# Attention scores from 64-row operands of one head each, instead of 128-row products against zero-padded query copies

**Trace summary.** The page is one execution under the profiler, slowest core; times in us unless marked ns, Lnnn a source line. Parts: engine busy times, 40 slices in busy tenths (PEclk is TensorE's granted clock), DMA queues, the critical chain, the costliest instruction groups (busy, mean ns, idle before and its releaser), DMA issues.

```text
span 1653.7 us, 29475 instructions; the slowest of 8 cores (1602.2 to 1653.7 us)
## 1 busy us (share of the span) xinstructions
PE 1385.8 (84%) x10961; PEld 794.1 (48%) x10961; DVE 554.9 (34%) x937; ACT 541.7 (33%) x710; POOL 496.7 (30%) x542
## 2 busy tenths in 40 slices
PE   1999868999995887957999706999899799979996
PEld 0555323444443443423334305667676567657675
DVE  2453556852236665334343530111111111101111
ACT  0334423221235666647788401111111111111111
POOL 2223001373110121111020243455454344434441
PEclk9999979999999999989999857999999999989998
DMA  9999998999999999999686794235637832962783
GB/s 194 228 109 107 115 116 102 201 169 116 161 111 109 112 167 133 101 101 148 65 127 205 136 144 141 46 59 138 163 59 245 242 57 44 314 186 47 234 240 75
DMA packets 87975, 230.13 MB, mean 139 GB/s; under 512 B 24288, under 2 KB 25312, under 8 KB 83488
## 3 DMA queue, kind: packets, MB, share of 16 engines
q0 software_dynamic: 75024, 172.67, 66.6%
q1 hardware_dynamic: 12816, 55.58, 13.5%
HBM read 520.43 MB, written 109.61 MB: 381 GB/s over the span
## 4 chain that ended last, share of the span: by engine, by line
PE 72%; DMA 9%; DVE 7%; issue 6%; ACT 4%; another core or an unknown queue 1%; POOL 1%; DVEq 0%; ACTq 0%; POOLq 0%
PE PSQ L556 15%; PE PO L572 15%; PE PSQ L433 7%; PE PO L450 5%; PE PSQ L300 3%; PE PSQ L388 3%; PE PSQ L291 3%; PE PSQ L367 3%; PE PO L468 2%; ACT N L1059 2%; PE PSQ L340 2%; DMA N<-aWv 2%; DMA accT<-wb,N 2%; DMA N<-wb,N 2%; PE PSQ L384 2%
## 5 line engine op out<-in xcount | busy, mean ns | idle before, releaser
L1059 ACT ACTIVATE N<-PSQ 128x1024 bf16<-128x1024 f32 (+1 forms) x320 | 276.1, 894 | 130.0 <-PE PSQ L436 62.9
L1096 ACT ACTIVATE N<-PSQ 128x512 bf16<-128x512 f32 x156 | 93.0, 597 | 527.9 <-PE PSQ L556 364.1
L433 PE MATMUL PSQ<-PTb,N 128*128 128x512 bf16 (+3 forms) x640 | 180.9, 353 | 68.5 <-ACT N L1059 37.1
L450 PE MATMUL PO<-N,accT 128*128 128x512 bf16 (+3 forms) x640 | 173.4, 353 | 0.1
L572 PE MATMUL PO<-accT,N 128*128 128x512 bf16 x640 | 148.0, 384 | 13.5 <-DMA accT<-wb,N 7.5
L556 PE MATMUL PSQ<-WSb,accT 128*128 128x128 bf16 x2560 | 152.5, 223 | 7.7 <-issue 5.4
L556 PE MATMUL PSQ<-WSb,N 128*128 128x128 bf16 x2432 | 147.1, 223 | 10.9 <-issue 6.7
L556 PEld LDWEIGHTS PSQ<-WSb,accT 128*128 128x128 bf16 x2560 | 149.5, 100 | 13.8 <-issue 9.3
L960 DVE COPY WSb<-PO 128x1024 bf16<-128x1024 bf16 x39 | 27.0, 692 | 371.6 <-remote 221.6
L556 PEld LDWEIGHTS PSQ<-WSb,N 128*128 128x128 bf16 x2432 | 142.4, 100 | 18.7 <-issue 14.4
L572 PE MATMUL PO<-N 128*128 128x512 bf16 x608 | 139.1, 379 | 9.5 <-issue 5.9
(11 more groups left out here) (240 smaller groups left out, 1854.0 us busy)
## 6 DMA issues: line engine op xcount, KB each, us to landing
wb<-w POOLq DMA_DIRECT2D x16, 2048.0 KB, 67.7
wb<-w POOLq DMA_DIRECT2D x8, 4096.0 KB, 72.8
accT<-x SPq DMA_DIRECT2D x16, 512.0 KB, 23.4
yd<-accT SPq DMA_DIRECT2D x16, 512.0 KB, 11.9
A<-yd SPq DMA_DIRECT2D x16, 512.0 KB, 16.7
out<-A SPq DMA_DIRECT2D x16, 512.0 KB, 16.2
accT<-wb SPq DMA_DIRECT2D x1, 4096.0 KB, 16.0
N<-wb SPq DMA_DIRECT2D x1, 4096.0 KB, 29.9
```

The costliest lines, as they stand in the source:

```text
L433: ins = pe.matmul(out=bank[:, off:512], lhsT=N1v[:, p, kc * 128:(kc + 1) * 128], rhs=QP[p % 2][:, o * 512 + off:(o + 1) * 512], start=True ...
L450: ins = pe.matmul(out=PO[pi % 2][:, o * 512 + off:(o + 1) * 512], lhsT=accB[:, p * 3072 + kc * 192 + o * 64:p * 3072 + kc * 192 + o * 64 + ...
L1059: a.activation(out=PT[n % NP].rearrange("p (o n) -> p o n", o=2)[:, :, off:512], in_=PSQ[:, (n % 2) * 1024:(n % 2) * 1024 + 1024].rearrang ...
L1096: a.activation(out=hidT[i % 2][:, n * 512:(n + 1) * 512], in_=QB[n], func=AF.Silu).then_inc(sm["a_silu"], 1)
```

**Timings so far.**

- device time, median of 3 runs: 1661.35 us (1644.91 to 1758.4)
- the profiled execution: 1655.28 us; span of its slowest core 1653.7 us
- busy over the span: TensorE, weight loads: 1385.8 us, 794.1 us
- busy over the span: VectorE, ScalarE, GpSimd: 554.9 us, 541.7 us, 496.7 us
- score products (line 433): 640 matmuls, 180.9 us busy
- products with the values (line 450): 640 matmuls, 173.4 us busy
- exponentials (line 1059): 320, 276.1 us busy
- from the first to the last score product: 490.5 to 915.9 us

**Task.**

```python
q = (h @ Wq).reshape(B, S, HEADS, hd)
c = h @ Wdkv
k = (c @ Wuk).reshape(B, S, HEADS, hd)
v = (c @ Wuv).reshape(B, S, HEADS, hd)
scores = jnp.einsum('bqhd,bkhd->bhqk', q, k) / jnp.sqrt(jnp.asarray(hd, h.dtype))
causal = jnp.tril(jnp.ones((S, S), bool))
scores = jnp.where(causal, scores, jnp.asarray(-1000000000.0, h.dtype))
a = jax.nn.softmax(scores, axis=-1)
out = jnp.einsum('bhqk,bkhd->bqhd', a, v).reshape(B, S, D)
return out @ Wo
```

**Patch.** The score product takes the 64 partitions of one head from the keys and from the queries directly. The padded copies, their buffers, their semaphore and the zeroing of the buffers go.

```diff
             if n >= 2:
 
                 pe.wait_ge(sm["a_exp"], n - 1)
-            if kc == 0:
-                pe.wait_ge(sm["v_qp"], 8 * g + p + 1)
             for o in range(2):
                 bank = PSQ[:, (n % 2) * 1024 + o * 512:(n % 2) * 1024 + (o + 1) * 512]
-                ins = pe.matmul(out=bank[:, off:512], lhsT=N1v[:, p, kc * 128:(kc + 1) * 128],
-                                rhs=QP[p % 2][:, o * 512 + off:(o + 1) * 512], start=True, stop=(kc < 4 * g))
+                ins = pe.matmul(out=bank[:, off:512], lhsT=N1v[64 * o:64 * o + 64, p, kc * 128:(kc + 1) * 128],
+                                rhs=N2q[64 * o:64 * o + 64, p, g * 512 + off:(g + 1) * 512], start=True,
+                                stop=(kc < 4 * g))
                 if kc >= 4 * g:
                     ins = pe.matmul(out=bank[:, off:off + 128], lhsT=idn, rhs=neg, start=False, stop=True)
             ins.then_inc(sm["t_sc"], 1)
...
-        def pad_queries(pi):
-            qg, p = pi // 8, pi % 8
-            if pi >= 2:
-                q2, p2 = (pi - 2) // 8, (pi - 2) % 8
-                v.wait_ge(sm["t_sc"], steps_before(q2, p2) + 4 * q2 + 4)
-            v.tensor_copy(out=QP[p % 2][0:64, 0:512], in_=N2q[0:64, p, qg * 512:(qg + 1) * 512])
-            v.tensor_copy(out=QP[p % 2][64:128, 512:1024], in_=N2q[64:128, p, qg * 512:(qg + 1) * 512]).then_inc(sm["v_qp"], 1)
...
-        v.wait_ge(sm["g_vone"], 3)
-        v.wait_ge(sm["a_pj"], 24)
-        v.wait_ge(sm["v_pj"], 24)
-        pad_queries(0)
-        pad_queries(1)
         for g in range(4):
             for p in range(8):
                 pi = 8 * g + p
                 if pi > 0:
                     pair_out((pi - 1) // 8, (pi - 1) % 8)
-                    if pi + 1 < 32:
-                        pad_queries(pi + 1)
...
-        g.wait_ge(sm["t_rb"], 32)
-        g.memset(PTb, 0.0).then_inc(sm["g_vone"], 1)
```

More of the change, by code:

```diff
@@ L40 @@
     "v_pj", "v_on", "v_orc", "v_or", "v_ti", "v_ln2", "v_y", "v_z", "v_logit", "v_rt", "v_oh", "v_gd", "v_pos", "v_tab",
-    "v_ev", "v_ysc", "v_qp", "v_sg",
+    "v_ev", "v_ysc", "v_sg",
     "a_r", "a_kexp", "a_v", "a_qexp", "a_den", "a_norm", "a_pj", "a_exp", "a_ss", "a_row", "a_z", "a_gx", "a_silu",
@@ L150, in build @@
     PT = [N3[:, 8192 + i * 1024:8192 + (i + 1) * 1024] for i in range(NP)]
-    QP = [PTb[:, 0:1024], PTb[:, 1024:2048]]
     OF = N3[:, 0:8192].bitcast(F32).rearrange("p (j n) -> p j n", n=512)
```

**Estimate beforehand.** The prediction saw no one engine bounding the causal attention throughout: ScalarE in the last windows, TensorE's program order with tail work, VectorE in group 0. It summed 1661 - 9 - 20 + 12 to 1620 to 1645, took 1644 us, range 1605 to 1710.

**Outcome.** The edit cost 2.0% of the run time.

The changed kernel takes 1682.91 us (median of 4 runs, 1672.88 to 1697.71) beside 1654.05 us of the kernel before: ratio 1.0196, 95% interval 1.0101 to 1.0292. It is slower; whether by more than 2% the interval leaves open. Ratios here leave out executions in which the chip disturbed the cores of one die; medians of small samples can hold such executions.

A forecast was written before the change was run, and what follows sets the result against it.

The forecast's parts named there:

- The wait on the copies: Causal attention: the wait on padded copies, 11.3 us in 8 waits, goes; part returns as exponential waits, 9 us off.
- The gain of two heads at once: Steps off the diagonal: both heads' score products run at once, 0.21 us in each of 192, half counted, 20 us off.
- The price of a border: Between 64- and 128-row products: early weight load lost, 0.04 us at each of 896 borders, 36 us in all.
- The rival that the prediction itself gave for a slower kernel: TensorE pipeline empties at 896 borders, 0.17 us each, 152 us, about half on path: some 1710 us; with milder forms 0.28.
- The share on the path: Causal attention: a third of the 36 us for borders between 64 and 128 rows lengthens the kernel, 12 us on.

**Why the prediction was wrong.**

The forecast was 1644 us (1661 - 9 - 20 + 12), faster than before by about 1%; the kernel takes 1682.91 us beside 1654.05, ratio 1.0196. The main cause of the measured outcome is the order of 64-row and 128-row products on the diagonal: each 128-row mask stands between the two heads' 64-row products. With only that order changed, both products ahead of both masks, the kernel went to 0.9939 of the kernel before (interval 0.9892 to 0.9986). The order costs in two ways: products start late, and in the first group of queries the clock stays low.

The wait on the copies was sized right. The prediction took 9 us for it; with the copies removed and 128-row products kept (of both heads at once, so that the scores are not those of the attention), the first group of queries took 29.6 us where the kernel before took 39.1, and the other groups moved by less than 5 us each.

The gain of two heads at once was the first step that failed. The prediction said that each of the 192 steps off the diagonal would give up to 0.21 us and that half of it, 20 us, would reach the end. The two products do run at once (0.39 us for both, 0.59 before), but the next product starts late at each border, that is, wherever a product follows one of other height, here on both sides of the pair: where no exponential holds it back a step takes 0.87 us, and four 128-row products take 0.86. Where ScalarE's exponentials set the pace, steps took 0.92 us before and 0.91 after. With 64 rows off the diagonal alone, the three groups that have such steps took 379.5 us together, and 380.0 before: no gain that stands out of the scatter between cores.

The price of a border was the second. The prediction put it at 0.04 us, the lag of a product behind its weight load, read from a place without a border, on the path in a third of 896 cases, 12 us in all. The trace shows 0.10 to 0.12 us: the next product starts 0.32 us after a 512-column product of other height, and 0.21 to 0.22 after one of its own. The rival that the prediction itself gave for a slower kernel, a pipeline that empties at every border at 0.17 us, was near in mechanism and a little high in price. The Trainium skill, TensorEngine Tiling (Array Packing), Key Properties, says that changing the tiling mode drains TensorE; the trace agrees in part, with these 0.10 to 0.12 us: the next product starts 0.32 us after one whose record lasts 0.39, so 0.07 us still overlap by the records, where 0.17 did before.

The share on the path was the third. The prediction took a third everywhere, so some 0.05 us for the four borders of a diagonal step. A full-width diagonal step went from 0.98 to 1.39 us, and back to 0.98 with the masks behind both products, which leaves two borders and lets the two heads' products run at once. In the second group, with four of eight steps of a pair on the diagonal, the 0.41 us over 32 steps are 13 of the 14.4 us lost, an estimate, so there nearly all is on the path. The group kept its loss (104.2 us, 90.8 before) when the first group alone was given the better order.

The clock was left out altogether, and in the first group it is the larger part. There every step is on the diagonal, and TensorE ran at the granted clock 0.50, the 1.2 GHz level, for nearly the whole group, where it had been 1.00 in most of it; the group took 54.0 us instead of 39.1, although the copies' wait was gone. With one more 128-row product a step, thrown away, five cores were at or near 1.00 from 500 us on and took 41.9 to 44.2 us, and the three that stayed longer at the lower level took 57.2 to 63.8. Taking off 32 added products at 0.22 us, 7 us, the group would stand at about 35 us at the higher clock, an estimate: of the 24 us over the kernel without copies, some 5 are borders and some 19 the clock. What lowers the clock was not isolated. On the core that the rows show it falls in both orders as the group begins (0.53 from 490 to 500 us, and 0.66 with the better order); with the better order it is back at 1.00 from 500 to 520 us, in the changed kernel it is 0.50 from 500 to 530 us and 0.69 from 530 to 560. That the borders keep it down is argued, not shown.

In the last two groups the same diagonal steps cost about the same on TensorE, but the groups moved by -0.9 and +3.5 us, with 10 to 25 us between cores. How much of the loss is hidden there stays open.

**What to carry to other kernels.**

Products of different height on TensorE are cheap only in runs of the same height: count the borders of a step and price each from the trace, and put what shares a height side by side, here both heads' products ahead of both masks. Two half-height products at once saved about as much as two borders cost, so in this loop, which alternates heights, what gain there was came from the copies that went away. Look at the granted clock of each stretch: a stretch in which TensorE is busy throughout can be at half of it.

**What was not expected of the hardware.**

In the first group a busy share of 30.00 of 30 us went with the granted clock 0.50, and 18.11 of 30 us, in the kernel before, with 1.00: the busy time of the records, which is the time with a matmul in flight, does not tell the clock. More work can take less time: 64 products added to that group took it from 54.0 to 47.0 us on five cores. With one product a step added, the same program held the higher clock on some cores of the chip and the lower one on others. The weight load of a product behind a border started 0.01 us ahead of it, where before it ran under the product ahead. The Trainium skill, TensorE: Matmul & The Clock Gate, Part 3, says that matmuls addressed to separate tiles of the array run concurrently; the trace agrees for the two 64-row halves, with 0.39 us for a pair of 512 columns and 0.39 for one alone.
